# Row maximum ahead of the previous tile's reciprocal in VectorE's order, in a two-layer attention kernel

### What is the reference?

```python
def layer(x):
    xn = group_norm(x, groups=32) * w + b
    q, k, v = conv1x1(xn, wq, bq), conv1x1(xn, wk, bk), conv1x1(xn, wv, bv)   # per head: 64 x 1024
    attn = softmax(einsum('bhcn,bhcm->bhnm', q, k) * 64 ** -0.5, axis=-1)     # per head: 1024 x 1024
    out = einsum('bhnm,bhcm->bhcn', attn, v).reshape(b, 512, 32, 32)
    return conv1x1(out, wp, bp) + x
```

### What was edited?

Within a step of VectorE's tile loop, `row_max(g)` stands ahead of `row_inverse(g - 1)` instead of behind it. The steps whose reciprocal was taken in the step before (`exp_early`) keep their order.

```diff
                     if g in SUM_AT:
                         out_sum(SUM_AT[g])
+                    if g < G:
+                        row_max(g)
                     if 1 <= g <= G and not exp_early(g - 1):
                         row_inverse(g - 1)
-                    if g < G:
-                        row_max(g)
                     if exp_early(g):
                         row_inverse(g)
```

### What does the profiler show before the change?

How to read it: one execution, slowest core, us unless ns; L and a number is a source line. 1 busy time by engine, 2 the same in 40 slices (tenths; PEclk the granted TensorE clock), 3 DMA queues, 4 the chain that set the end, 5 groups by cost and what they waited for, 6 DMA issues and landing times.

```text
span 542.5 us, 8506 instructions; the slowest of 8 cores (538.8 to 542.5 us)
## 1 busy us (share of the span) xinstructions
PE 504.6 (93%) x2656; PEld 374.7 (69%) x2656; DVE 382.7 (71%) x692; ACT 382.5 (70%) x721; POOL 407.8 (75%) x490
## 2 busy tenths in 40 slices
PE   1999899999999999999989989999999999999997
PEld 1777677767666767677668867776766666676675
DVE  3844777777777777886483377777777787778743
ACT  2366788788878888876224587888888878888730
POOL 1654978888888888888353377888888888888830
PEclk9999999999999999999989999999999999999999
DMA  7044747556565765631000747655575565455214
GB/s 235 28 84 131 128 100 123 108 122 126 123 121 114 126 122 119 121 60 39 11 0 14 201 87 118 103 121 100 119 133 103 112 106 100 97 98 97 48 29 148
DMA packets 91292, 55.26 MB, mean 102 GB/s; under 512 B 73072, under 2 KB 73200, under 8 KB 91248
## 3 DMA queue, kind: packets, MB, share of 16 engines
q1 hardware_dynamic: 90816, 54.29, 49.8%
q10 hardware_dynamic: 432, 0.42, 0.3%
HBM read 10.65 MB, written 2.10 MB: 23 GB/s over the span
## 4 chain that ended last, share of the span: by engine, by line
PE 48%; POOL 23%; DVE 13%; ACT 7%; issue 5%; DMA 2%; POOLq 0%; SPq 0%; ACTq 0%
POOL probs L375 8%; PE ps_s L920 8%; PE ps_t L937 8%; PE ps_qk L857 6%; PE ps_s L1010 5%; POOL pair L390 5%; PE ps_pv L956 5%; PE ps_s L868 4%; DVE probs_t_low L731 4%; PE ps_s L896 3%; POOL pair L387 3%; DVE neg_max L719 3%; PE ps_pv L967 3%; ACT probs L526 3%; POOL va L415 3%
## 5 line engine op out<-in xcount | busy, mean ns | idle before, releaser
L526 ACT ACTIVATE probs<-ps_s,neg_max 128x1024 f32<-128x1024 f32 x128 | 143.1, 1118 | 51.5 <-DVE neg_max L719 50.1
L375 POOL TENSOR_SCALAR probs<-probs,row_inv 128x1024 f32<-128x1024 f32 x128 | 144.3, 1127 | 34.6 <-DVE row_inv L725 25.8
L719 DVE TENSOR_REDUCE neg_max<-ps_s 128x1 f32<-128x1024 f32 x128 | 154.5, 1207 | 0.0
L920 PE MATMUL ps_s<-k_lh,q_parts 128*128 128x512 f32 x512 | 149.4, 413 | 4.5 <-issue 4.0
L731 DVE TENSOR_TENSOR probs_t_low<-ps_t,probs_t 128x384 f16<-128x384 f32 x256 | 130.2, 550 | 17.8 <-ACT probs_t L537 15.1
L537 ACT ACTIVATE probs_t<-ps_t 128x384 fp32r<-128x384 f32 x256 | 111.2, 488 | 26.4 <-PE ps_t L937 25.3
L937 PE MATMUL ps_t<-cst,probs 128*128 128x128 f32 x768 | 109.5, 278 | 11.9 <-DVE probs_t_low L731 10.9
L937 PEld LDWEIGHTS ps_t<-cst,probs 128*128 128x128 f32 x768 | 86.2, 140 | 48.1 <-issue 31.9
L920 PEld LDWEIGHTS ps_s<-k_lh,q_parts 128*128 128x128 f32 x512 | 86.9, 189 | 20.0 <-issue 7.1
L857 PE MATMUL ps_qk<-xn,wqk 128*128 128x512 f32 x336 | 95.0, 393 | 0.0
L390 POOL TENSOR_TENSOR pair<-probs,pair 128x256 f16<-128x256 f32 x128 | 86.5, 676 | 10.7
(11 more groups left out here) (72 smaller groups left out, 520.8 us busy)
## 6 DMA issues: line engine op xcount, KB each, us to landing
k_lh<-qk_part SPq DMA_DIRECT2D x64, 128.0 KB, 2.3
q_parts<-qk_part SPq DMA_DIRECT2D x32, 256.0 KB, 3.1
q_parts<-qk_part SPq DMA_DIRECT2D x64, 128.0 KB, 3.2
raw<-weights SPq DMA_DIRECT2D x31, 256.0 KB, 2.9
pair_t<-pair SPq DMA_TRANSPOSE x128, 2.5
out<-xin SPq DMA_DIRECT2D x8, 256.0 KB, 2.1
xin<-x SPq DMA_DIRECT2D x3, 512.0 KB, 9.8
xin<-x SPq DMA_DIRECT2D x2, 256.0 KB, 5.5
```

The source lines that it names most:

```text
L375: nc.gpsimd.tensor_scalar(probs[:, s, :], probs[:, s, :], row_inv[:, g % 4:g % 4 + 1], PROB_SCALE, ALU.mult, ALU.mult).then_inc(s_norm, 1)
L526: nc.scalar.activation(probs[:, g % LAG, :].rearrange("p (b n) -> p b n", b=2), ps_s[:, b:b + 2, :], ACT.Exp, bias=neg_max[:, g % 4:g % 4 ...
L719: nc.vector.reduce_max(neg_max[:, g % 4:g % 4 + 1], ps_s[:, b:b + 2, :], AX.XY, negate=True).then_inc(s_max, 1)
L920: last = nc.tensor.matmul(ps_s[:, b + k, :], q_parts[:, w, s, P * qt:P * qt + P], k_lh[:, s, HALF * k:HALF * k + HALF], start=w == 0, stop ...
```

### What were the times without the change?

| | |
|---|---|
| time, median of 3 runs | 546.5 us (546.2 to 567.16) |
| profiled execution | 544.47 us; span of its slowest core 542.5 us |
| PE busy | 504.6 us (93%) |
| DVE busy | 382.7 us (71%) |
| ACT busy | 382.5 us (70%) |
| POOL busy | 407.8 us (75%) |
| chain that ended last | PE 48%, POOL 23%, DVE 13%, ACT 7%, issue 5% |
| granted TensorE clock | 0.997 on this core's die |

### What was expected?

TensorE, busy 95% of the tile loop, sets the pace, GpSimd (83%) close behind. Some 14 x 1.0 us at heads' first scores, less a few us regained, gives +11.5 us on 546.5: 558 us, range 547 to 570.

### Did it help?

Slower: a run takes 2.8% more time than it did.

The changed kernel takes 561.31 us (median; 559.46 to 563.45), the kernel before 546.37 us beside it: a ratio of 1.0282 (95% interval 1.0251 to 1.0314), 14.9 us slower. The profiled execution took 561.56 us, its slowest core 559.7 us. The granted TensorE clock is no reason: on cores 0 to 3 it was 0.999 to 1.0 of full speed, 0.997 before, and they too took 11.7 to 14.6 us longer.

What follows compares the result with a forecast made beforehand.

Steps and rivals of the forecast that it cites:

- the earlier maxima buy nothing: VectorE's row maxima outside exp_early steps come only 0.1 to 0.9 us earlier; no TensorE wait ends with an earlier maximum.
- a reciprocal comes about 1.0 us later and GpSimd starts that much later: Where exponentials are nearly ready, the reciprocal stands behind a 1.21 us maximum instead of 0.23 us waiting, delaying GpSimd's scaling.
- some 14 x 1.0 us reach TensorE by each head's first scores: Late GpSimd delays the next head's low queries and keys, their DMAs and first scores, once per new head, both layers.
- the transposes have about 0.5 us of slack and may add a little: TensorE's transposes behind GpSimd's next scaling: about 0.5 us of slack, so only a small addition to the loss.
- the way to the other side: GpSimd's slack, about a tenth of each group, swallows later reciprocals; earlier exponentials cut TensorE stalls: about 541 us; no separate chance.
- +11.5 us: Whole-kernel loss on 546.5 us: 14 x 1.0 us, perhaps a little from transposes, less a few us from shrinking stalls.

### Why was the prediction right in direction and size, and wrong in its route?

The main cause: in the steps with g % 4 == 0, which also hold the output sum, VectorE comes to the reciprocal without idle time, and the exchange puts it a whole row maximum later (from the start of the output sum to the reciprocal, 0.71 us became 1.86). The reciprocal is one link of a loop: reciprocal, scaling on GpSimd, transposes on TensorE, their split, output sum, next reciprocal. The maximum is now in that loop, and the group of four tiles takes 13.61 us instead of 13.18. With the exchange in these steps alone the kernel took 560.1 us against 545.7, with all of it 561.3 against 546.4. That the delay comes round by this loop is read from the timelines; the experiments took away the waits ahead of each head's first scores, 27.1 us of GpSimd's work and the stretch of the scaling, one at a time, and about 10 us of the loss or more stayed each time.

- That the earlier maxima buy nothing: right. VectorE's waits for exponentials fell from 78.0 to 38.6 us and ScalarE's for maxima from 50.1 to 13.2, and TensorE gained from neither. With the exchange only in the steps where a maximum came 0.9 us earlier (g % 4 == 2) the kernel took 547.1 us against 545.7.
- That a reciprocal comes about 1.0 us later and GpSimd starts that much later: right in kind, wrong in the place. It was said of the step ahead of the next head's queries and keys (g % 4 == 1). There GpSimd waits for no reciprocal in the changed kernel, because it is already late from the step before, whose reciprocal the prediction had not priced. It had looked at reciprocals that waited for exponentials, and this one had not. With the exchange in the g % 4 == 1 steps alone the kernel took more, 566.0 us; in the full change the two delays overlap in one wait of GpSimd per group.
- That some 14 x 1.0 us reach TensorE by each head's first scores: this is the step that failed. The idle time ahead of scores did grow, by 7.6 us instead of 14, but it followed the loss and did not carry it: with GpSimd taking the low part of the queries and keys ahead of that of the attention output these waits were almost gone (2.1 us), the idle time ahead of transposes rose from 17.0 to 25.5 us, and the time stayed at 561.4 us, 17.0 above the kernel before with the same order on GpSimd. The loss comes in every group of four tiles, 0.43 us each over nine groups of the first layer and 0.41 over nine of the second, not in 14 of the 32.
- That the transposes have about 0.5 us of slack and may add a little: too small. They lie on the route. TensorE's wait for the scaling ahead of them rose from 0.8 to 16.6 us, in place of 10.9 us of waiting for VectorE's split.
- That GpSimd's slack might swallow the delay, the way to the other side: it did not, though GpSimd is busy only 73% of the span. The prediction took the idle share as slack ahead of the late reciprocal; but GpSimd waits there for the reciprocal itself, and the wait moved with it, from 25.8 to 41.7 us.
- The size, +11.5 us against +14.9 measured, came from a sum over the wrong route: 14 waits of 1.0 us, less a few us, against some 0.43 us in each of 32 groups. That the range, 547 to 570 us, held the 561.3 us, and that 558 us was near, was luck.

One thing beside the loss: the scaling of 128 x 1024 values took 1.61 us instead of 1.13 where VectorE's subtraction of two tiles in SBUF had started 0.08 us ahead of it. The Trainium skill, SBUF — State Buffer, section Who interferes with whom, says that a VectorE instruction with two SBUF inputs contends with a GpSimd instruction that reads SBUF, and that the order of issue decides who is held up. The trace agrees both ways: with the exchange in g % 4 == 1 alone, where the scaling had started 0.26 us earlier, it took 1.12 us and the subtraction 1.40 instead of 0.69; beside VectorE's split, one of whose inputs is in PSUM, the scaling stayed at 1.12 us. With this subtraction cut to 16 of 512 columns the kernel took 553.8 us, against 541.7 for the kernel before with the same cut: 12.1 of the 14.9 us remained, so the stretch is the smaller part at most.

What stays open: where a new head begins, a second loop by GpSimd's further work, the DMAs of queries and keys and the first scores was of nearly the same length in the changed kernel (0.19 us longer in the group that was followed). How the 14.9 us divide between the two was not measured. With 27.1 us less work on GpSimd the changed kernel took 556.1 us, about 5 less, and the kernel before was not run with that cut. Why the exchange in the g % 4 == 1 steps alone costs 20.3 us was not tested either.

### What carries over to other kernels?

In an engine that runs in order, an exchange delays the instruction that goes behind by the length of the other, less the wait that stood in front of it. Work this out for every kind of step: here a 1.2 us maximum was next to free where the reciprocal had waited 0.83 us (547.1 us against 545.7), but not where it had waited 0.23 us (566.0) or not at all (560.1). Then follow the delayed result around to itself: if a chain through other engines comes back to the same instruction in the next group, its delay is paid in every group, and an engine that is busy 75% of the time is no cushion. A wait that grows beside a loss (here ahead of each head's first scores) is a cause only if removing it gives the time back.

### What did the runs show that was not expected?

Two delays of the same kind did not add: the exchange in one kind of step cost 14.5 us, in another 20.3, in both and a third 14.9. And the page's chain that ended last gave GpSimd 63% of the changed kernel's span, yet 27.1 us less work on GpSimd made it only 5 us faster. The chain had put GpSimd's idle time ahead of the scaling (0.80 us in the group that was followed) down to "issue" and stayed on GpSimd, where the timeline names VectorE's reciprocal as what ended the wait. A share of the chain is worth no more than the step at which it crosses from one engine to another.
